# Attention inside a four-block kernel: query and key blocks turned in halves through the bank of the maxima, and the first stacks in memory of their own

### What does this kernel compute?

```python
q = _apply_rotary((x @ wq).reshape(b, s, H, HD), cos, sin)
k = _apply_rotary((x @ wk).reshape(b, s, H, HD), cos, sin)
v = (x @ wv).reshape(b, s, H, HD)
scores = jnp.einsum('bqhd,bkhd->bhqk', q, k) * scale
scores = jnp.where(causal[None, None], scores, jnp.finfo(scores.dtype).min)
probs = jax.nn.softmax(scores, axis=-1)
out = jnp.einsum('bhqk,bkhd->bqhd', probs, v).reshape(b, s, d)
return out @ wo
```

### Which lines change?

1. Block 0 is turned one tile earlier, after tile 5, and its ACT and DVE steps come one turn of their loops earlier. Its stacks get memory of their own: `q_first` in the upper half of `y`, `k_first` in the room of two `probs` buffers. So pairs 0 to 3 read these, and the first sixteen TWOs use four buffers instead of six.
2. TURN leaves the ring. Each block is turned in two halves (q, then k) of four transposes through bank 6, the bank of the maxima; a half waits for DVE's subtract of the half before and for the last placed maxima to be read. PLACE waits for the last half. The halves stand after TWO of now_b (i = 0) and after PV (i = 0), where one TURN stood after the first ONE of the period. SP's writes wait for each half.
3. wo now goes where q_first was, so SP loads it when pair 3's last TWO is done, and GpSimd splits it at FLIP 3 to 6.
4. Waits at the start of the stage are moved: PE waits for the last rotations and copies step by step in `ring_free`, and for `qk` only at TURN; ACT makes the identity copy, and DVE clears `max_row`, before `qk` is complete.

The diff, cut to its core:

```diff
+        with ExitStack() as first_q:
+            sb(first_q, "beside_first_q", [P, 4, D])
+            q_first = sb(first_q, "q_first", [P, 4, S], F32R)
...
+            with ExitStack() as first_k:
+                sb(first_k, "beside_first_k", [P, 4, 2, S])
+                k_first = sb(first_k, "k_first", [P, 4, S], F32R)
...
-            todo = [(STACK, stack * (m > 0), 0), (TWO, now_a, 0), (ONE, next_a, 3), (TURN, ahead, 0), (PLACE, now_b, 0),
-                    (TWO, now_a, 1), (ONE, next_a, 2), (PV, m - 1, 3), (TWO, now_b, 0), (ONE, next_a, 1), (STACK, stack * (m == 0), 0), (TWO, now_b, 1), (ONE, next_a, 0), (PV, m, 0),
+            todo = [(STACK, stack * (m > 0), 0), (TWO, now_a, 0), (ONE, next_a, 3), (PLACE, now_b, 0),
+                    (TWO, now_a, 1), (ONE, next_a, 2), (PV, m - 1, 3), (TWO, now_b, 0), (TURN, ahead, 0), (ONE, next_a, 1),
+                    (STACK, stack * (m == 0), 0), (TWO, now_b, 1), (ONE, next_a, 0), (PV, m, 0), (TURN, ahead, 1),
...
-        RINGED = [e for e in PERIODS if e[0] in (ONE, TWO, TURN, FLIP)]
+        RINGED = [e for e in PERIODS if e[0] in (ONE, TWO, FLIP)]
...
+        FIRST = 16
+        slot_of = [n % 4 if n < FIRST else (n - FIRST) % PROBS for n in range(len(TWOS))]
...
-            sp.wait_ge(sem("w_split"), 3)
-            sp.dma_start(RAW[2], a["wo"].rearrange("(k p) n -> p k n", p=P)).then_inc(sem("wo_in"), 16)
...
+                if G == 3:
+                    sp.wait_ge(sem("scores_t"), nth[TWO, 3, TB - 1] + 1)
+                    sp.dma_start(RAW[2], a["wo"].rearrange("(k p) n -> p k n", p=P)).then_inc(sem("wo_in"), 16)
...
-                    sp.wait_ge(sem(ready), G + 1)
                     for j in range(2):
+                        sp.wait_ge(sem(ready), 2 * G + j if G else 1)
...
                 if G == 0:
+                    pool.wait_ge(sem("w_split"), 3)
+                elif G <= 2:
                     pool.wait_ge(sem("proj"), 3 * NT)
-                elif G >= 2:
+                else:
                     pool.wait_ge(sem("scores_t"), nth[TWO, 4 * G - 5, TB - 1] + 1)
...
-                    nc.scalar.activation(turned_hi(g), pair_of_banks(e), ACT.Copy).then_inc(sem("block_hi"), 1)
+                    nc.scalar.activation(turned_hi(g)[:, i, :], bank[6][:, :], ACT.Copy).then_inc(sem("block_hi"), 1)
...
-                    nc.vector.tensor_tensor(turned_lo(g), pair_of_banks(e), turned_hi(g).bitcast(F32), ALU.subtract).then_inc(sem("block_split"), 1)
+                    nc.vector.tensor_tensor(turned_lo(g)[:, i, :], bank[6][:, :], turned_hi(g)[:, i, :].bitcast(F32),
+                                            ALU.subtract).then_inc(sem("block_split"), 1)
...
-                    if u == NT - 2:
+                    if u == NT - 3:
...
-                    ring_free(e)
-                    turn_block(g, pair_of_banks(e))
+                    pe.wait_ge(sem("block_split"), halves)
+                    if places:
+                        pe.wait_ge(sem("q_less_max"), places)
+                    halves += 1
+                    pe.wait_ge(sem("qk_ready"), 2 * TB * (g // KD + 1))
+                    turn_block(g, i, bank[6]).then_inc(sem("block_psum"), 1)
...
+                    pe.wait_ge(sem("block_split"), halves)
+                    places = g + 1
```

More of the change, by code:

```diff
@@ L184, in sandwich @@
                         if (1 <= p < NPR // 4 if what in (TURN, STACK) else 0 <= p < (NQ if what in (FLIP, PV) else NPR))]
-        RINGED = [e for e in PERIODS if e[0] in (ONE, TWO, TURN, FLIP)]
+        RINGED = [e for e in PERIODS if e[0] in (ONE, TWO, FLIP)]
         nth = {}
-        for what in (ONE, TWO, TURN, FLIP):
+        for what in (ONE, TWO, FLIP):
             for n, e in enumerate([e for e in RINGED if e[0] == what]):
@@ L200, in sandwich, with probs_of @@
         XT = (xt_hi, xt_lo)
+        FIRST = 16
+        slot_of = [n % 4 if n < FIRST else (n - FIRST) % PROBS for n in range(len(TWOS))]
+        before_in_slot = [max((k for k in range(n) if slot_of[k] == slot_of[n]), default=None) for n in range(len(TWOS))]
+        def probs_of(e):
+            return probs[:, slot_of[nth[e]], :, :]
         def stacked(xt, g):
+            if g < 4:
+                return (q_first if xt is xt_hi else k_first)[:, g, :]
             return xt[:, 2 * (g // 4 % 2):2 * (g // 4 % 2) + 2, :].rearrange("p k n -> p (k n)")[:, g % 4 * S:(g % 4 + 1) * S]
@@ L1240, in _ @@
                                       lambda i, k: W[i][:, j, k, :], range(KD)).then_inc(sem("proj"), 1)
-                    if u == NT - 2:
+                    if u == NT - 3:
                         pe.wait_ge(sem("qk_ready"), 2 * TB)
                         pe.wait_ge(sem("xt_ready0"), NT)
-                        turn_block(0, psum[:, 6:8, :])
+                        for j in range(2):
+                            ins = turn_block(0, j, bank[6 + j])
+                        ins.then_inc(sem("block_psum"), 1)
             pe.wait_ge(sem("consts_in"), 6 * 16)
-            pe.wait_ge(sem("qk_ready"), 2 * NT)
-            pe.wait_ge(sem("v_ready"), NT)
             pe.wait_ge(sem("v_ones"), 1)
@@ L1255, in ring_free @@
                 n = RINGED.index(e)
-                if n >= 3:
+                if n < 3:
+                    pe.wait_ge(sem("rotated"), 2 * NT - 2 + n)
+                    pe.wait_ge(sem("v_ready"), NT - 1 + n // 2)
+                else:
                     before = RINGED[n - 3]
-                    reader = {ONE: "row_max", TWO: "exp", TURN: "block_split", FLIP: "o_ready"}[before[0]]
-                    pe.wait_ge(sem(reader), nth[before] + 1 + (before[0] == TURN))
+                    reader = {ONE: "row_max", TWO: "exp", FLIP: "o_ready"}[before[0]]
+                    pe.wait_ge(sem(reader), nth[before] + 1)
             def masked(dst, lhs, rhs, diagonal):
@@ L1270, in masked @@
                 return ins
+            halves, places = 1, 0
             for e in PERIODS:
@@ L1313, in _ @@
                         ins = nc.tensor.matmul(bank[7][32 * four:32 * four + 32, i * P:S], v[:, TB * b + i, col:col + 32],
-                                               probs[:, nth[TWO, pair, i] % PROBS, h, 0:(TB - i) * P], start=(i == 0), stop=(i == TB - 1))
+                                               probs_of((TWO, pair, i))[:, h, 0:(TB - i) * P], start=(i == 0), stop=(i == TB - 1))
                     ins.then_inc(sem("pv"), 1)
```

41 lines of the change are left out of this document (21 added, 20 removed).

### What does the profiler show before the change?

How to read it: one execution, slowest core, us unless ns; L and a number is a source line. 1 busy time by engine, 2 the same in 40 slices (tenths; PEclk the granted TensorE clock), 3 DMA queues, 4 the chain that set the end, 5 groups by cost and what they waited for, 6 DMA issues and landing times.

```text
span 896.0 us, 12432 instructions
## 1 busy us (share of the span) xinstructions
PE 770.9 (86%) x4387; PEld 559.8 (62%) x4387; DVE 557.7 (62%) x1130; ACT 316.8 (35%) x504; POOL 433.4 (48%) x545
## 2 busy tenths in 40 slices
PE   4799487988899878868998889899699999779995
PEld 3578344544545446646886767777487777568884
DVE  5443276776778719997546686886967555760015
ACT  3111034445545535522422433323253333233420
POOL 3233113432323317455645675657576575556632
PEclk9899768898989979979999999999799999889998
DMA  8100573244442040145585343445233231133201
GB/s 296 48 0 1 165 218 104 101 144 165 165 166 95 1 155 4 52 143 189 194 267 187 121 122 117 145 134 168 74 103 97 68 86 48 47 95 105 77 10 47
DMA packets 56941, 101.34 MB, mean 113 GB/s; under 512 B 13616, under 2 KB 17200, under 8 KB 54704
## 3 DMA queue, kind: packets, MB, share of 16 engines
q1 hardware_dynamic: 54576, 83.78, 29.2%
q0 software_dynamic: 2304, 16.78, 5.5%
HBM read 74.58 MB, written 27.00 MB: 113 GB/s over the span
## 4 chain that ended last, share of the span: by engine, by line
PE 54%; DVE 27%; POOL 5%; issue 5%; ACT 4%; DMA 3%; SPq 1%; DVEq 0%; ACTq 0%; POOLq 0%
PE psum L1392 18%; PE psum L1412 11%; PE psum L1215 7%; PE psum L1313 4%; DVE negmax L916 4%; PE psum L1302 3%; DVE bnst L984 2%; DVE w_hi L929 2%; ACT probs L743 2%; DMA xt_lo<-turned 2%; PE psum L1264 2%; PE psum L1448 2%; DVE stage_w L1076 1%; DVE hn L1153 1%; PE psum L1287 1%
## 5 line engine op out<-in xcount | busy, mean ns | idle before, releaser
L1392 PE MATMUL psum<-xt_hi,wgu_hi 128*128 128x512 f32 (+1 forms) x352 | 144.4, 410 | 7.8 <-issue 7.8
L673 POOL TENSOR_TENSOR wgu_lo<-raw,wgu_hi 128x512 fp32r<-128x512 f32 (+1 forms) x88 | 118.5, 1353 | 60.1 <-ACT wgu_hi L803 60.0
L1392 PE MATMUL psum<-xt_hi,wgu_lo 128*128 128x512 f32 (+1 forms) x352 | 143.0, 406 | 0.0
L1392 PE MATMUL psum<-xt_lo,wgu_hi 128*128 128x512 f32 (+1 forms) x352 | 142.2, 404 | 0.0
L916 DVE TENSOR_REDUCE negmax<-psum 128x2 f32<-128x1024 f32 (+3 forms) x128 | 104.9, 822 | 54.4 <-PE psum L1268 52.2
L649 POOL TENSOR_SCALAR_AFFINE_SELECT probs<-probs 128x256 f32<-128x256 f32 x128 | 52.3, 409 | 154.9 <-ACT probs L743 154.7
L743 ACT ACTIVATE probs<-psum 128x1024 f32<-128x1024 f32 (+3 forms) x128 | 88.4, 704 | 107.2 <-PE psum L1302 106.2
L1055 DVE TENSOR_TENSOR hf<-sg,psum 128x512 f32<-128x512 f32 (+1 forms) x44 | 30.1, 684 | 100.7 <-PE psum L1392 71.6
L1392 PEld LDWEIGHTS psum<-xt_hi,wgu_hi 128*128 128x128 f32 (+1 forms) x352 | 67.3, 191 | 24.7 <-issue 9.6
L673 POOL TENSOR_TENSOR wd_lo<-raw,wd_hi 128x512 fp32r<-128x512 f32 (+1 forms) x44 | 59.8, 1370 | 39.9 <-ACT wd_hi L810 39.8
L1412 PE MATMUL psum<-wd_hi,h_hi 128*128 128x512 f32 (+1 forms) x176 | 73.3, 416 | 6.7 <-DVE y L1064 3.9
(11 more groups left out here) (193 smaller groups left out, 1482.3 us busy)
## 6 DMA issues: line engine op xcount, KB each, us to landing
raw<-full SPq DMA_DIRECT2D x60, 256.0 KB, 2.7
raw<-in_gu_t SPq DMA_DIRECT2D x40, 256.0 KB, 3.6
xt_hi<-turned POOLq DMA_DIRECT2D x8, 1024.0 KB, 5.2
xt_lo<-turned POOLq DMA_DIRECT2D x8, 1024.0 KB, 8.4
stage_w<-in_w SPq DMA_DIRECT2D x30, 256.0 KB, 3.2
full<-stage_w SPq DMA_DIRECT2D x30, 256.0 KB, 2.0
turned<-w_hi SPq DMA_DIRECT2D x56, 128.0 KB, 5.1
turned<-w_lo SPq DMA_DIRECT2D x28, 128.0 KB, 3.4
```

What stands on the lines that cost most here:

```text
L673: nc.gpsimd.tensor_tensor(lo, src, hi.bitcast(F32), ALU.subtract).then_inc(sem("w_lo"), 1)
L1392: ins = nc.tensor.matmul(bank[q % 3][0:n, :], (wgu_hi, wgu_lo)[hi_w][:, q % 4, k, 0:n], XT[hi_x][:, k, ch * 512:ch * 512 + 512], start=ite ...
```

### How fast was the old version?

| What | Before |
|---|---|
| Median of the runs | 898.45 us |
| Profiled execution, its own time | 898.1 us |
| Span of its trace, first to last instruction | 896.0 us |
| Busy share of the span | PE 86%, DVE 62%, POOL 48%, ACT 35% |
| Mean granted clock of PE | 0.928 |

### What did the forecast say?

PE's chain of waits at the projections' end and in the attention stage was taken as the bound; 2.3 + 4.0 + 15.4 - 0.4 = 21.3 us off the profiled 898.1 gave 876.8, stated as 877, range 870 to 889.

### Faster or slower?

Run time went down by 1.6%.

The changed kernel takes 884.17 us (median of four runs, 883.24 to 884.65) against 898.68 for the kernel before in the same comparison: a ratio of 0.9839, 95% interval 0.9822 to 0.9856, so 14.5 us less. The profiled execution took 884.07, its span 882.0 against 896.0. In two later comparisons the same kernel took 877.47 (877.17 to 883.13) and 880.15 (875.56 to 884.36), ratios 0.9774 (0.9751 to 0.9798) and 0.9791 (0.9762 to 0.9819). The accounting here goes by the first profile.

What follows compares the result with a forecast made beforehand.

Steps and rivals of the forecast that it cites:

- likeliest case: Whole kernel, 66%: turning-period excess of 0.4 to 1.8 us, second stack 3 us either way, giving 870 to 883 us.
- (a): Five block-turning periods: the clock still falls in each, only 2.07 - 1.1 us per period gained; 887.3 us; chance 13%.
- (b): Stack transfers: stack 1 lands 2.6 us later, PE waits 2.5 for stack 2, clock lost once; 884.3 us; chance 10%.
- four signs of being right: First-stack loads issued by 97; second stack's scores near 130; five turning periods near 12.0 at clock 1.00; plain periods 10.87.
- Five periods: Attention periods that turn a block: excess over a plain period falls to 1.1 us each, clock 1.00; 15.4 us gained.
- First stack: Between projections and first scores: loads go out after GpSimd's last add, at 96.5 to 97.05 instead of 99.09; 2.3 us gained.
- (e): Before the first scores: first stack comes no earlier because GpSimd's queue holds it longer than 96.5; 879 us; chance 2%.
- To the second stack: First score to stack 1's load: pair 0's TWO 1.0 us earlier, 3.0 saved before pair 1's; load issued 4.0 earlier.
- The landing: Stack 1's load: kept at 10.04 us beside block 2's writes; bounds 6.98 and 10.04 + 2.6.
- Wo load and third stack: Period at 148.90: 1 MB of output weights loads beside stack 2 and block 3's writes; 0.4 us charged, bounds 0 and 2.5.
- (c): Turning periods: the two halves run serially, DVE standing behind ACT twice, 3.9 us instead of 1.1; 890.8 us; chance 5%.
- (d): Plain periods: the clock falls there too, 2.8 us each, making the kernel slower; 913 us; chance 4%.

### Why was the prediction right, and what its sum lacked?

The forecast was "877", in a range of 870 to 889; 884.17 lies in it, 7.2 us above the point. It lies outside the 870 to 883 that the prediction gave its likeliest case: the range reaches so far only because it takes in rivals (a) and (b), and neither occurred. Of the four signs of being right two came, the five periods near 12.0 at 1.00 and the plain ones at 10.87; the loads went out at 98.83 and not by 97, and the second stack's scores began at 132.54 and not near 130, both behind projections that ended 2.4 us later. By its own steps:

*Five periods.* 15.4 forecast, 15.55 measured. The excess over a plain period was put at 1.1 us between bounds of 0.4 and 3.9; it is 1.07 (11.94 - 10.87). The clock of 1.00 came as put, and rival (a) fell. The Trainium skill (TensorE: Matmul & The Clock Gate, A second HAM failure mode: psum-queue depth-cycling) says that frequent small idles between groups of products, with PSUM banks cycled, make the clock swing. The turning periods don't bear that out either: periods with idle times of 0.29 and 0.21, and even 0.29, 0.77 and 0.76, hold 1.00.

*First stack.* 2.3 forecast; 0.2 by the clock on the wall, 2.62 by PE's idle time (10.48 - 7.86). The step was right, and its two reasons are shown: without the earlier turn the idle time is 10.54, with the loads ahead of the last add 2.15. The mis-sized part is the fixed start: the projections, "which ends at about the same 96.5", ended at 98.92 in this profile and between 96.5 and 99.9 in the others, and GpSimd's last add, "which still ends at 96.48", at 98.89. So rival (e), GpSimd's queue holding the loads beyond 96.5, with a chance of 2%, is what this profile shows by the clock on the wall.

*To the second stack.* 4.0 forecast within 2.5 to 6.4, 3.55 measured. Pair 0's TWO came 9.38 after the first score instead of 10.15, so 0.8 of the 1.0; pair 1's came 3.50 behind it (119.66 - 116.16) instead of 6.44 (123.58 - 117.14), so 2.9 of the 3.0. The load went out 3.3 earlier (15.81 after the first score instead of 19.13). The landing kept its 10 us: 9.95 from 122.59, against 10.04; that block 2's writes would take another 2.6 from it, as the Trainium skill's rule of queues served in turn (DMA: Bandwidth & Descriptors, SWDGE vs HWDGE vs iDMA) was read, the trace does not show.

*What the sum lacked.* "So the wait only shrinks unless the landing takes under 9 us" failed: PE waited 2.39 instead of 2.25 us, because it ran at full clock from 124.39 on and reached the wait sooner (its 64x384 product at 126.63 takes 0.34; in the kernel before, also after the load's issue, the one at 130.59 takes 0.52). And the wait was priced at its length alone, though the stretch behind it is 12.60 long before, at a clock of 0.73, and 10.53 without a wait. That is 2.05 us lost; the end of attention lost 2.20, with the same operations and waits at 0.61 instead of 0.82, from a cause that stays open; the rest 1.08. Together with the projections these make up the gap: 2.1 (2.3 - 0.2) + 0.45 + 2.05 + 2.20 + 1.08 less 0.15 for the periods and 0.4 for the wo load is 7.3.

*Wo load and third stack.* 0.4 charged, nothing measured: the third stack's period is 10.86 (159.11:169.97) though DMA is busy 0.92 of the one before. Rival (b)'s transfers did not take it back; that its 884.3 is the measured time is chance. Rival (c) is no rival at these places, but it is real one place earlier, where it costs 6.4 us a period and makes the kernel slower than before; (d) did not occur, the plain periods are 10.86 to 10.87.

So the sign is shown, and the mechanism of the turning periods and of the first stack by taking out each part. The forecast gain was 21.3 us; 14.5 were measured in the first comparison, 22.4 and 18.7 in the two later ones (899.91 - 877.47, 898.82 - 880.15). That one of them meets the forecast is luck as far as the sum goes: the spread comes from the projections' end and from the clock behind the wait and at the end of attention, and the working held no term for these.

### What carries over to other kernels?

Put a producer whose reader is slow where TensorE has other work until that reader is through, in banks that nobody else in the ring needs: here halves at such places, still in the ring, gave 8.3 us, leaving the ring 7.3 more, and the wrong place undid both. Price a wait of TensorE by its length and by what the half clock behind it costs, which was more than the wait here (up to 4.1 us behind 2.4). Before memory is spent to free a load, look whose queue issues it: here three lines in GpSimd's program (872.6 us) and one moved entry more (870.0) gained what the memory had only made possible.

### What did the runs show of the hardware that was not expected?

Single idle times of TensorE up to 0.77 us left the granted clock at 1.00, even 2.1 us of them in a period of 13.37; a period with one of 1.66 had 0.78, one with a pair of 1.41 and 1.50 had 0.64. The price of the same wait was not fixed: the kernel before has waits of 1.65 to 1.67 in its five turning periods, with clocks of 0.78 and 0.88 in turn, and the end of attention, with the same waits, had 0.82 before and 0.61 after. The wait of 0.66 us for stack 1 was followed by a clock of 1.00, one of 0.82 by 0.73. Thirty matmuls right before a stage with short waits kept the clock up for 5.6 us of it (109.03 to 114.65), no longer. And the first projection starts anywhere between 15.10 and 18.11 us from profile to profile, set by the arrival of the inputs, so a gain of 2 us at the front can't be read from an absolute time, only from the idle time itself.
